# GpSimd's scaling of the second layout of x moved up in its queue, its factors stored in token order

## The chip, the cores and the metric

One core of one Trainium2 chip runs the kernel. The time is the device time of one execution in microseconds (us). Rows of the profile name the engines PE (TensorE, matrix products), PEld (its weight loads), DVE (VectorE), ACT (ScalarE), POOL (GpSimd) and SP (SyncE, which here only issues transfers; SPq and POOLq are issues on those queues).

## The reference, cut to what matters

x holds 64 sequences of 128 tokens with 256 features, ctx a context of the same shape.

```python
x = x + cross_attention(layernorm(x), ctx, ctx, Wq, bq, Wk, bk, Wv, bv, Wo, bo)   # 16 heads of 16
x = x + moe(layernorm(x), router, gating, up, down)                               # 8 experts, 512 wide

def layernorm(x):                       # eps 1e-5, no weights
    return (x - mean(x)) / sqrt(var(x) + eps)

def moe(x, ...):
    probs = softmax(x @ router)                         # 8 experts
    w, idx = top_k(probs, 2); w = softmax(w)            # two experts of each token
    y_e = (silu(x @ gating[e]) * (x @ up[e])) @ down[e]
    return sum of w_e * y_e over the two
```

All data are float32. The attention weights Wq are centred over their rows in the kernel, so that the first layernorm of x, as the queries need it, is a multiplication of x by one factor a token, rstd = (var + eps) ^ -0.5.

## The kernel before, in words

The kernel has two stages. In the first, attention and routing, 64 sequences are worked through in 16 groups of four (`GROUP`); `run_stage_a` calls each engine's `stage_a(g, ...)` for g = 0 to 15, and within it b = 0 to 3 runs over the sequences i = 4g + b. In the second, the tokens, sorted by expert in DRAM (`sorted_x`), go through the experts in units of 256 or 128 rows.

Every engine has its own queue, written by hand in program order; what crosses engines waits on a semaphore (`wait_ge`). Within a group the engines work at different sequences at one time. For sequence i TensorE forms the scores (L635), VectorE takes their maxima over keys (`row_maxes`, L1121, from PSUM, 128x2048 to 128x16), TensorE transposes the maxima (`swap_max`, L641), VectorE subtracts them from the queries (`take_max_off`, L1128) and TensorE forms the scores again, transposed (L649), for ScalarE's exponential. In the middle of that TensorE does work of neighbours: keys and queries of group g + 1 (L602), the product of the probabilities with the values of sequence i - 1 (L660), the output projection of i - 2.

The queries of group g + 1 come from xnT, which is x in its second layout (features on partitions, tokens along the row) times rstd. The steps towards xnT, all for group g + 1 during group g or shortly ahead of it, are these:

- VectorE forms var + eps (`first_eps`, L1104) in the last sequence of group g - 1; GpSimd takes the power (`root`, L468).
- SyncE stores the 128x4 factors in DRAM (`store_rstd`, L324), issues the key and query heads of the next sequence (`spread_keys`, `spread_queries`, L314), and when the store has landed (`s_rstd_out`) repeats the row of 512 factors over all partitions (`repeat_rstd`, L331, into `rstd_rep`); then it loads x's second layout (`load_xT`, L296), and every other sequence a piece of the expert weights (`load_weight`, L302), all through one queue.
- GpSimd multiplies (`scale_xT`, L488, 128x1024), in sequence b = 1, once xT and factors have landed and the queries of group g are done; TensorE's `queries(g + 1, 0)` in sequence b = 2 waits for it (`s_scaled`).

In DRAM the factors lie token by token, four sequences beside each other, so GpSimd reads the repeated row with a stride of four.

GpSimd has other work in its queue: `write_rows` (L496) scatters rows of 1,044 bytes, 128 at a time, into `sorted_x` for the group three before, two at b = 1 after the scores of that sequence and one more after the product L660 (`s_att`); `root2` (L472) is the power for the second layernorm of group g - 1; `keep_x` (L481, 128x1024) adds the output bias to x.

VectorE's queue at b = 1 ends with routing steps of group g - 2 (`route_second`, `route_third`, L1191 to L1201) and `keep_raw` (L1166, L1168). The next sequence, b = 2, begins with `second_shift` (L1116), which waits for `root2` (`s_rstd2`), and only behind it come the maxima of that sequence. `divide_by_sums` (L1139, L1142) and `turn_attn` (L1149) stand in each sequence.

Of the kernel before, what the change touches and what calls it, by code (L numbers as in the profile page):

```python
# [15 lines left out]
P = 128  # L16
SEQS, TOK, D = 64, 128, 256
HEADS, DK = 16, 16
EXPERTS, F = 8, 512
GROUP = 4  # L20
GROUPS = SEQS // GROUP
DC = D // P
# [48 lines left out]
def moe_attention(nc, x, ctxT, wq, bq, wk, bk, wv, bv, wo, bo, router, gating, up, down, xT, woT, out):  # L71
# [4 lines left out]
    with ExitStack() as ctx:  # L76
        def sb(name, shape, dt=fp32):
            return ctx.enter_context(nc.sbuf_tensor(name, shape, dt))

        def sem(name):  # L80
            return ctx.enter_context(nc.semaphore(name))
# [3 lines left out]
        rstd_rows = nc.dram_tensor("rstd_rows", (GROUPS, TOK * GROUP), fp32, kind="Internal").ap()  # L85
# [26 lines left out]
        var_eps, var_eps2, rstd, rstd2, shift1, shift2 = (  # L112
            sb(n, [P, GROUP]) for n in ("var_eps", "var_eps2", "rstd", "rstd2", "shift1", "shift2"))
        xn = sb("xn", [P, GROUP, D])
        xnT = sb("xnT", [P, DC, GROUP * TOK])
        rstd_rep = xn[:, 2:4].rearrange("p s d -> p (s d)")
# [15 lines left out]
        xT_sb = sb("xT_sb", [P, DC, GROUP * TOK])  # L132
# [92 lines left out]
        s_score, s_max, s_maxT, s_less = (sem(n) for n in ("scores_ready", "row_max_ready", "row_max_swapped", "queries_less_max"))  # L225
# [59 lines left out]
        def _(sp):  # L285
# [35 lines left out]

            def store_rstd(g):
                sp.wait_ge(s_rstd, g + 1)
                sp.dma_start(rstd_rows[g].rearrange("(t b) -> t b", b=GROUP), rstd[:],  # L324
                             allow_slow_non_contiguous=True).then_inc(s_rstd_out, 16)

            def repeat_rstd(g):
# [33 lines left out]
            def stage_a(g, u, far):  # L361
                for b in range(GROUP):
                    i = g * GROUP + b
                    nxt = g + 1 < GROUPS
                    if b == 0 and nxt and g > 0:
                        store_rstd(g + 1)
                    if i == 1:
                        load_xT(1)
                    if 0 < i < SEQS - 1:
                        spread_keys(i + 1)  # L370
                    if 0 < i < SEQS - 1:
                        spread_queries(i + 1)
                    if b == 0 and nxt and g > 0:
                        repeat_rstd(g + 1)
                        load_xT(g + 1)
                    if i == 1:
                        store_rstd(1)
                        repeat_rstd(1)
                    if b == 3 and far:
                        wait(sp, s_v, g * GROUP + GROUP)  # L380
                        load_ctx(g + 2, u)
                    if b == 1 and g > 0:
                        store_x1(g - 1)
                    if b == 2 and far:
                        wait(sp, s_ln, (g + 2) * LN_STEPS)
                        wait(sp, s_xbo, g + 2)
                        load_x(g + 2)
                    if i % 2 == 0 and 2 <= i < 2 + 2 * 3 * EXPERTS:
                        load_weight(i // 2 - 1)
# [43 lines left out]
        def _(pool):  # L433
# [32 lines left out]
            def root(g):  # L466
                wait(pool, s_ln, g * LN_STEPS + LN_STEPS)
                nc.gpsimd.tensor_tensor(rstd[:], var_eps[:], minus_half[:], ALU.pow).then_inc(s_rstd, 1)  # L468

            def root2(g):  # L470
                wait(pool, s_ln2, g + 1)
                nc.gpsimd.tensor_tensor(rstd2[:], var_eps2[:], minus_half[:], ALU.pow).then_inc(s_rstd2, 1)  # L472

            def keep_x(g, u):
                if g == 0:
                    wait(pool, s_norm, 1)
                if not isinstance(g, int) or g > 1:
                    wait(pool, s_x1, (g - 1) * GROUP)
                wait(pool, s_score, g * GROUP - 1)
                wait(pool, s_shift2, g - 1)  # L480
                nc.gpsimd.tensor_tensor(x_bo[:, u, :, 0:D], x_sb[:], bo_sb[:].unsqueeze(1).broadcast_to([P, GROUP, D]),  # L481
                                        ALU.add).then_inc(s_xbo, 1)

            def scale_xT(g):
                pool.wait_ge(s_piece, g * 4)
                pool.wait_ge(s_xT, (g + 1) * 16)
                pool.wait_ge(s_rstd_rep, g * 16)
                nc.gpsimd.tensor_tensor(xnT[:].rearrange("p c (b t) -> p c b t", t=TOK), xT_sb[:].rearrange("p c (b t) -> p c b t", t=TOK),  # L488
                                        rstd_rep.rearrange("p (t b) -> p b t", b=GROUP).unsqueeze(1).broadcast_to([P, DC, GROUP, TOK]),
                                        ALU.mult).then_inc(s_scaled, 1)  # L490

            def write_rows(g, part):
                wait(pool, s_route, g * ROUTE_STEPS + ROUTE_STEPS)
                pool.nop(nofuse=True)
                for i in part:
                    pool.indirect_dma_start(  # L496
                        out=sorted_x[:, :], out_offset=bass.IndirectOffsetOnAxis(ap=slots_now[:, g % 2, i:i + 1], axis=0),
                        in_=xn2[:, g % ROOMS, i % GROUP, :], in_offset=None).then_inc(s_rows_out[g % ROOMS], 16)

            def stage_a(g, u, core, prev, prev2, prev3, nxt, far):  # L500
                for b in range(GROUP):
                    i = g * GROUP + b
                    if b == 2 and nxt:
                        keep_x(g + 1, 1 - u)
                    if g >= 3:
                        pool.wait_ge(s_score, i + 1)
                        if b == 0 and g >= 4:
                            write_rows(g - 4, (6,))
                        if b == 1:
                            write_rows(g - 3, (0, 1))  # L510
                        if b == 3:
                            write_rows(g - 3, (4,))
                        pool.wait_ge(s_att, i)
                        if b == 0 and g >= 4:
                            write_rows(g - 4, (7,))
                        if b == 1:
                            write_rows(g - 3, (2,))
                        if b == 2:
                            write_rows(g - 3, (3,))
                        if b == 3:  # L520
                            write_rows(g - 3, (5,))
                    if b == 1 and prev:
                        root2(g - 1)
                    if b == 1 and nxt:
                        scale_xT(g + 1)
                    if b == 3 and far:
                        root(g + 2)

# [8 lines left out]
            for i in range(SPARE_TILES):  # L537
                pool.dma_start(sorted_x[SPARE + i * P:SPARE + (i + 1) * P, :], blank[:]).then_inc(s_blank, 16)
            pool.dma_start(out[TOKENS:TOKENS + P, :], blank[:, 0:D]).then_inc(s_blank, 16)
            run_stage_a(stage_a)  # L540
            pool.wait_ge(s_res, (GROUPS - 1) * 16)
            pool.wait_ge(s_blank, BLANKS * 16)
# [1050 lines left out]
```

## Time and profile before

| what | value |
|---|---|
| median of 3 runs | 1250.28 us (1247.09 to 1250.34) |
| profiled execution | 1250.89 us, its span 1248.9 us |
| TensorE busy | 1188.3 us, 95% of the span |
| VectorE busy | 688.6 us, 55% |
| ScalarE busy | 504.9 us, 40% |
| GpSimd busy | 471.0 us, 38% |
| mean granted clock of TensorE | 0.994 of full speed |

The span reaches from the first to the last instruction. The share of busy time is a mean over both stages. The first ends at about 545 us. A group there takes 30 to 34 us, by the distance of the scale L488 from one group to the next (265.68 and 297.64 us, for instance).

### The profile page before, as it was taken

How to read it: one execution, taken by the hardware profiler on the slowest of the kernel's cores; microseconds unless marked ns; L12 is line 12 of the kernel's file. 1: busy time of each engine (PE TensorE's matmuls, PEld its weight loads, DVE VectorE, ACT ScalarE, POOL GpSimd, SP SyncE). 2: the span in 40 equal slices, each digit the busy share in tenths (PEclk: the TensorE clock that was granted, in tenths of full speed). 3: DMA queues.
4: the chain of work that ended last, by engine and by line, in shares of the span. 5: the costliest groups of instructions: out<-in, count | busy, mean ns of one | idle time of the engine just before them, and what ended most of it. 6: DMA issues, size and time to landing. Idle time of an engine off the chain costs nothing.

```text
span 1248.9 us, 29993 instructions
## 1 busy us (share of the span) xinstructions
PE 1188.3 (95%) x10878; PEld 963.5 (77%) x10879; DVE 688.6 (55%) x1800; ACT 504.9 (40%) x806; POOL 471.0 (38%) x371
## 2 busy tenths in 40 slices
PE   8899899989989999899999999999999999999997
PEld 6666566666666666688888888888888888888997
DVE  3688888889989998854463222222222222222332
ACT  3355455555555555555422222222222222222442
POOL 3322444444444444225554432322222222222322
PEclk9999999999999999999999999999999999999999
DMA  6654555665665544334444433333333334333332
GB/s 173 140 155 135 165 165 160 175 175 179 180 174 173 167 138 134 92 61 99 80 77 77 79 52 51 51 51 51 51 51 51 51 50 53 52 51 43 52 51 37
DMA packets 180752, 125.01 MB, mean 100 GB/s; under 512 B 106241, under 2 KB 161793, under 8 KB 180641
## 3 DMA queue, kind: packets, MB, share of 16 engines
q1 hardware_dynamic: 153152, 85.37, 28.2%
q0 software_dynamic: 26400, 37.09, 17.2%
q8 instruction: 73, 1.20, 0.4%
q10 hardware_dynamic: 1088, 1.05, 0.3%
q14 instruction: 39, 0.31, 0.1%
HBM read 61.18 MB, written 45.49 MB: 85 GB/s over the span
## 4 chain that ended last, share of the span: by engine, by line
PE 58%; DVE 1%; DMA 1%; issue 0%; POOL 0%; ACT 0%; SPq 0%; POOLq 0%; DVEq 0%
PE banks L602 57%; DMA out<-x_sb,token 1%; DVE row_max L1121 0%; PE banks L635 0%; PE banks L660 0%; DMA heads<-qT 0%; PE banks L641 0%; PE banks L649 0%; DVE att_rows L1134 0%; DVE q_less L1128 0%; POOL out L549 0%; ACT qT L950 0%; DVE xnT L1351 0%; DVE x_sb L1477 0%; SPq L314 0%
## 5 line engine op out<-in xcount | busy, mean ns | idle before, releaser
L549 POOL DMA_INDIRECT out<-x_sb,token x135 | 210.5, 1560 | 415.0 <-DVE x_sb L1477 347.7
L1471 DVE TENSOR_TENSOR heads<-qT,banks 128x1024 f32<-128x1024 f32 (+1 forms) x75 | 83.6, 1115 | 339.9 <-PE banks L602 331.6
L968 ACT ACTIVATE qT<-banks 128x1024 f32<-128x1024 f32 (+1 forms) x75 | 70.4, 938 | 462.7 <-PE banks L602 443.1
L602 PE MATMUL banks<-down_sb,heads 128*128 x1080 | 245.5, 379 | 0.9 <-DVE heads L1471 0.9
L602 PE MATMUL banks<-xnT,kT 128*128 128x256 f32 (+1 forms) x1216 | 242.8, 357 | 0.6 <-DVE xnT L1351 0.6
L602 PE MATMUL banks<-xnT,probs 128*128 128x256 f32 (+1 forms) x1184 | 238.4, 359 | 0.0
L602 PEld LDWEIGHTS banks<-xnT,kT 128*128 128x128 f32 x1216 | 212.1, 190 | 25.9 <-issue 0.7
L602 PEld LDWEIGHTS banks<-xnT,probs 128*128 128x128 f32 x1184 | 208.4, 190 | 25.1
L602 PEld LDWEIGHTS banks<-down_sb,heads 128*128 128x128 f32 x1080 | 204.0, 190 | 28.2 <-issue 1.1
L496 POOL DMA_INDIRECT sorted_x<-xn,slots_now x128 | 125.5, 980 | 236.3 <-PE banks L660 84.8
L1121 DVE TENSOR_REDUCE row_max<-banks 128x16 f32<-128x2048 f32 x64 | 146.5, 2290 | 26.4 <-PE banks L635 24.9
L962 ACT ACTIVATE probs<-banks 128x512 f32<-128x512 f32 (+1 forms) x192 | 128.1, 740 | 45.9 <-PE banks L649 45.9
L1477 DVE TENSOR_SCALAR x_sb<-banks,weight 128x256 f32<-128x256 f32 x135 | 59.8, 480 | 123.5 <-PE banks L602 108.1
L649 PEld LDWEIGHTS banks<-q_less,heads 32*128 32x128 f32 x2048 | 64.3, 190 | 35.8 <-issue 27.4
L635 PE MATMUL banks<-heads 32*128 32x128 f32 x2048 | 71.7, 275 | 9.8 <-DMA heads<-qT 8.6
L649 PE MATMUL banks<-q_less,heads 32*128 32x128 f32 x2048 | 76.5, 286 | 2.6 <-DVE q_less L1128 2.6
L635 PEld LDWEIGHTS banks<-heads 32*128 32x128 f32 x2048 | 64.1, 187 | 14.7 <-issue 14.4
L602 PE MATMUL banks<-wo_sb,attnT 128*128 128x265 f32 x256 | 74.1, 412 | 1.1
L660 PEld LDWEIGHTS banks<-probs,v_aug 128*32 128x32 f32 x2048 | 52.0, 109 | 27.6 <-issue 27.0
L660 PE MATMUL banks<-probs,v_aug 128*32 128x128 f32 x2048 | 69.2, 276 | 0.0
L602 PE MATMUL banks<-xnT,wq_sb 128*128 128x512 f32 (+1 forms) x136 | 65.1, 607 | 3.9 <-issue 3.0
L602 PE MATMUL banks<-wv_sb,ctxT_sb 128*128 128x256 f32 x256 | 65.9, 380 | 0.4 <-ACT probs L962 0.4
(191 smaller groups left out, 1231.3 us busy)
## 6 DMA issues: line engine op xcount, KB each, us to landing
xn<-sorted_x SPq DMA_DIRECT2D x240, 64.0 KB
x_sb<-in_x SPq DMA_DIRECT2D x16, 512.0 KB, 4.3
ctxT_sb<-in_ctx SPq DMA_DIRECT2D x16, 512.0 KB
heads<-kT SPq DMA_DIRECT2D x128, 64.0 KB
heads<-qT SPq DMA_DIRECT2D x128, 64.0 KB
xT_sb<-in_xT SPq DMA_DIRECT2D x16, 512.0 KB
out<-x SPq DMA_DIRECT2D x16, 512.0 KB
gate_sb<-_L_ffn_kernel_gating_EDF SPq DMA_DIRECT2D x8, 512.0 KB
```

Source lines behind the costliest of these rows:

```text
L496: pool.indirect_dma_start(out=sorted_x[:, :], out_offset=bass.IndirectOffsetOnAxis(ap=slots_now[:, g % 2, i:i + 1], axis=0), in_=xn2[:, g ...
L549: pool.indirect_dma_start(out=out[:, :], out_offset=bass.IndirectOffsetOnAxis(ap=token[:, v, h:h + 1], axis=0), in_=ys[:, 2 * u + h, :], i ...
L602: last = nc.tensor.matmul(dst, lhsT, rhs, start=(i == 0), stop=(i == len(pairs) - 1))
L635: last = nc.tensor.matmul(score_banks(i)[:, j, c * TOK:(c + 1) * TOK], q_heads[strip(j), i % 2, c, :], k_heads[strip(j), i % 2, c, :], sta ...
L649: last = nc.tensor.matmul(score_banks(i)[:, j, c * TOK:(c + 1) * TOK], k_heads[strip(j), i % 2, c, :], q_less[strip(j), c, :], start=True, ...
L660: last = nc.tensor.matmul(bank[32 * j:32 * j + 32, q * TOK:(q + 1) * TOK], v_aug[:, i % 3, 4 * q + j, :], probs[:, j, c, :], start=True, s ...
L962: nc.scalar.activation(probs[:, j:j + n].rearrange("p j h t -> p j (h t)"), score_banks(i)[:, j:j + n], ACT.Exp, scale=DK ** -0.5).then_in ...
L968: nc.scalar.activation(gatedT[:, 0:w * F], all_banks[:, 1024 * place:1024 * place + w * F], ACT.Silu).then_inc(s_silu, 1)
L1121: nc.vector.reduce_max(row_max[:].rearrange("p (j r a) -> p j r a", r=16, a=2)[:, :, 0:4, 1], score_banks(i).rearrange("p j (h t) -> p j h ...
L1471: nc.vector.tensor_tensor(fusedT[:, u, 0:w * F], gatedT[:, 0:w * F], gate_up[:, 1024:1024 + w * F], ALU.mult).then_inc(s_fuse, 1)
L1477: last = nc.vector.tensor_scalar(ys[:, 2 * u + h, :], work[:, 0, h * D:(h + 1) * D], weight[:, v, h:h + 1], None, ALU.mult)
```

## The change

The store writes the 512 factors sequence by sequence: DRAM position 128 b + t in place of 4 t + b. GpSimd's multiplication then reads the repeated row with stride one and needs no four-dimensional form. `scale_xT` is called at the beginning of b = 1, ahead of GpSimd's wait for the scores, its row writes and `root2`, in place of behind them, and has a wait of its own for the scores of sequence 4g + 1 (`s_score` at 4(g + 1) - 2). SyncE's and VectorE's queues keep their order.

```diff
@@ def store_rstd(g):
-                sp.dma_start(rstd_rows[g].rearrange("(t b) -> t b", b=GROUP), rstd[:],
+                sp.dma_start(rstd_rows[g].rearrange("(b t) -> t b", t=TOK), rstd[:],
                              allow_slow_non_contiguous=True).then_inc(s_rstd_out, 16)
@@ def scale_xT(g):
                 pool.wait_ge(s_rstd_rep, g * 16)
-                nc.gpsimd.tensor_tensor(xnT[:].rearrange("p c (b t) -> p c b t", t=TOK), xT_sb[:].rearrange("p c (b t) -> p c b t", t=TOK),
-                                        rstd_rep.rearrange("p (t b) -> p b t", b=GROUP).unsqueeze(1).broadcast_to([P, DC, GROUP, TOK]),
+                pool.wait_ge(s_score, g * 4 - 2)
+                nc.gpsimd.tensor_tensor(xnT[:], xT_sb[:], rstd_rep.unsqueeze(1).broadcast_to([P, DC, GROUP * TOK]),
                                         ALU.mult).then_inc(s_scaled, 1)
@@ def stage_a (GpSimd)
                     i = g * GROUP + b
+                    if b == 1 and nxt:
+                        scale_xT(g + 1)
                     if b == 2 and nxt:
                         keep_x(g + 1, 1 - u)
...
                     if b == 1 and prev:
                         root2(g - 1)
-                    if b == 1 and nxt:
-                        scale_xT(g + 1)
```

## Rows read from the trace of the kernel before

**Rows 1.** Busy time by stage: us, busy of each engine, PEclk, DMA share, GB/s.

```profile
0.00:545.00 545.00, 491.37 (x7408) 344.53 (x7410) 455.20 (x1168) 278.90 (x563) 227.75 (x203) 0.99 0.55 156
```

**Rows 2.** Waits: who waited for whom, us in total, times, longest.

```profile
PE banks L641 <- DVE row_max L1121: 26.1, 19, 2.4
...
SPq L331 <- DMA rstd_rows<-rstd: 7.8, 5, 5.0
```

**Rows 3.** Timeline of group 7 across engines: start, us, instruction, idle before it.

```profile
250.24 1.04 POOL L468 TENSOR_TENSOR rstd<-var_eps,minus_half 128x4 f32<-128x4 f32 x1 [0.73 <-DVE var_eps L1104]
251.30 0.34 SPq L324 DMA_DIRECT2D rstd_rows<-rstd  x1
254.25 0.53 SPq L331 DMA_DIRECT2D xn<-rstd_rows  x1
257.68 1.07 PE L635 MATMUL banks<-heads 32*128 32x128 f32 x32
260.85 0.96 POOL L496 DMA_INDIRECT sorted_x<-xn,slots_now  x1 [0.30 <-issue]
264.39 1.30 POOL L472 TENSOR_TENSOR rstd<-var_eps,minus_half 128x4 f32<-128x4 f32 x1
265.68 2.88 POOL L488 TENSOR_TENSOR xnT<-xT_sb,xn 128x1024 f32<-128x1024 f32 x1
265.77 2.83 DVE L1198 TENSOR_TENSOR tied<-rest,second 128x32 f32<-128x32 f32 x1
269.73 2.29 DVE L1121 TENSOR_REDUCE row_max<-banks 128x16 f32<-128x2048 f32 x1
272.07 0.33 PE L641 MATMUL banks<-ident,row_max 128*128 128x128 f32 x1 [2.19 <-DVE row_max L1121]
272.51 1.04 POOL L496 DMA_INDIRECT sorted_x<-xn,slots_now  x1 [0.17 <-issue]
```

**Rows 4.** Single lines: duration ns min/median/max, first and last start.

```profile
L488 POOL TENSOR_TENSOR xnT<-xT_sb,xn x15: 2843/2866/2977, 41.6 to 490.7; 128x1024 f32<-128x1024 f32 x15
L481 POOL TENSOR_TENSOR x_bo<-x_sb,bo_sb x16: 2342/2357/2532, 17.3 to 495.0; 128x1024 f32<-128x1024 f32 x16
L1198 DVE TENSOR_TENSOR tied<-rest,second x16: 191/2808/2845, 101.7 to 610.9; 128x32 f32<-128x32 f32 x16
L331 SPq DMA_DIRECT2D xn<-rstd_rows x15: 338/518/528, 36.1 to 480.2; - x15
```

**Rows 5.** Timeline of TensorE: the transposes of third sequences, groups 1, 2, 3, 14.

```profile
74.06 0.33 PE L641 MATMUL banks<-ident,row_max 128*128 128x128 f32 x1 [0.63 <-DVE row_max L1121]
...
105.33 0.33 PE L641 MATMUL banks<-ident,row_max 128*128 128x128 f32 x1 [1.84 <-DVE row_max L1121]
...
137.82 0.33 PE L641 MATMUL banks<-ident,row_max 128*128 128x128 f32 x1 [2.39 <-DVE row_max L1121]
...
497.11 0.47 PE L641 MATMUL banks<-ident,row_max 128*128 128x128 f32 x1 [2.39 <-DVE row_max L1121]
```

**Rows 6.** Busy time by stretch, behind the idle of group 3.

```profile
138.00:142.00 4.00, 4.00 (x22) 1.74 (x25) 3.20 (x12) 0.67 (x1) 1.11 (x2) 0.57 0.54 155
```

**Rows 7.** Timeline of group 0, VectorE and GpSimd.

```profile
41.50 0.75 DVE L1128 TENSOR_TENSOR q_less<-heads,banks 128x256 f32<-128x256 f32 x2 [1.01 <-PE banks L695]
41.56 2.85 POOL L488 TENSOR_TENSOR xnT<-xT_sb,xn 128x1024 f32<-128x1024 f32 x1 [6.55 <-DMA xn<-rstd_rows]
43.52 1.18 DVE L1142 TENSOR_TENSOR attn<-att_rows,inv_sum 128x256 f32<-128x256 f32 x1
```

**Rows 8.** Busy time by stretch, from the repeat's first data in group 7.

```profile
255.40:260.40 5.00, 5.00 (x76) 3.60 (x74) 4.59 (x20) 2.80 (x5) 1.78 (x2) 1.00 0.93 174
```

**Rows 9.** Timeline of SyncE's issues at the start: the bias loads.

```profile
1.85 0.46 SPq L341 DMA_DIRECT2D bk_sb<-in_L_xattn_bk  x1
2.35 0.54 SPq L341 DMA_DIRECT2D bq_sb<-in_L_xattn_bq  x1
```

**Rows 10.** DMA issues: count, KB each, us from issue to landing.

```profile
bk_sb<-in_L_xattn_bk SPq DMA_DIRECT2D x1, 1.0 KB, 5.6
bq_sb<-in_L_xattn_bq SPq DMA_DIRECT2D x1, 1.0 KB, 5.6
```

## The prediction

> **What bounds the kernel now.** I read the busy time by stage first. In the attention stage, the first 545 us, TensorE is busy 491 us and VectorE 455 [rows 1]; the expert stage behind it is TensorE alone and the change does not touch it. So only idle time of TensorE before 545 us can be won. The list of waits says who causes it: TensorE's transpose of the row maxima (L641) waited 26.1 us for VectorE's maxima (L1121) in 19 waits [rows 2].
>
> The timeline of one group shows where [rows 3]. GpSimd writes rows (L496), takes the power for the second norm (L472, 264.39) and only then scales xT (L488, 265.68 to 268.56). VectorE's 128x32 comparison L1198 starts 0.09 us later and takes 2.83 us. Over the kernel it takes 2.81 in the middle and 0.19 at least [rows 4]: it reads both inputs from SBUF and stands still until GpSimd's instruction is done. It sits in VectorE's queue ahead of the third sequence's maxima, which start at 269.73, and TensorE idles 2.19 us before 272.07. This wait recurs at the third sequence in groups 1 to 14, in 13 of them visibly: 0.6 to 2.4 us each, 22.9 us together (groups 1, 2, 3 and 14 stand in [rows 5]); the other 3.2 us of the 26.1 lie elsewhere. It costs more than itself at times: after the idle 2.39 us at 137.82, TensorE's granted clock averaged 0.57 over 4 us [rows 5, 6], that is mostly the lower of its levels, 1.2 instead of 2.4 GHz. 4 x 0.43 = 1.7 us are lost that way; four idles (2.26 to 2.39 us) were followed by such a dip, some of the same size were not.
>
> **What the change takes away.** The scale moves ahead of the three row writes and the power, to just behind the second sequence's scores. What runs on VectorE there is the maximum from PSUM, then differences and sums with one input in PSUM. In group 0 the scale already ran so: q_less (41.50, 0.75 us for two) was not stretched beside L488 (41.56), while L1142, with two inputs in SBUF, took 1.18 us [rows 7]. So L1198 falls back to 0.19 and VectorE is at the third maximum 2.64 us earlier. The scale itself should shrink: with the factors read at stride one it has the shape of L481, also 128x1024, which takes 2.36 us against 2.87 [rows 4]. The bounds are 2.36 and 2.87; I take 2.36, as L481 differs from the new form by nothing that the rows show.
>
> **What is late next.** The scale now stands in front of what it stood behind. The third maximum waits for second_shift, which waits for the power L472, and L472 is queued on GpSimd behind scale and row writes. So the start of the scale decides, and that is no longer GpSimd's order but the landing of xT. SyncE issues the repeat of the factors at 254.25 and xT behind it [rows 3]. Together they are 786 kB. From 255.4 to 260.4 the engines moved 174 x 5 = 870 kB [rows 8], of which 134 kB are a row write (128 rows of 1,044 B); the rest of the 786 follows by about 260.6. With some 1 us to the signal (a 2 KB store needs nearly 3 us from issue to release [rows 3], and I put a good third of that behind the data) xT is there at 261.6, 7.3 us after the repeat's issue. Groups differ in what else is queued; I take 7.0 as the mean, 6 to 8 as ends. The second scores are done at 258.75, so the new wait on them does not bind.
>
> Now the sum, from the repeat's issue to the third maximum, as a mean of groups 3 to 14. Before: issue to scale 10.8 us (9.5 to 11.7 in the twelve; the first and last of fifteen are in [rows 4]), and 4.05 from the scale's start to the maximum (265.68 to 269.73): 14.85. After: 7.0 to landing, 0.15 to start, 2.36 scale, then 0.17 + 1.04 for the first row write behind an elementwise instruction (272.51), twice 0.30 + 0.96 for the others (260.85), 0.05, 1.04 for the power when VectorE leaves it alone (as the like L468 at 250.24), 0.2 to shift and maximum: 14.5. So the stall mostly changes its cause: VectorE waits for GpSimd's power in place of the port. The gain is 0.3 us a group, 3.6 in twelve. Groups with a late scale before (11.7) gain over 1 us, those with an early one (9.5) lose about 1.
>
> Groups 1 and 2 have no row writes. There the wait mostly goes: 0.63 wholly, and of 1.84 [rows 5] about 0.9, since the scale will meet L1142 and the power comes behind it: 1.5. Group 0 waits for the factors themselves and gains 0.5 from the shorter scale, which the store below takes back.
>
> **The store.** It now writes 512 runs of 4 B where it wrote 128 of 16 B, and SyncE's repeat waits for its landing. The cover is what SyncE issues between, 251.30 to 254.25; it is nearly used up, since SyncE already waited 7.8 us there in five groups, one of them 5.0 [rows 2]. The nearest rows for 4 B runs are the bias loads: two of 256 runs, issued 0.50 us apart, land 5.6 us after issue each [rows 9, 10], so 256 runs cost 0.5 us at most, and 384 more 0.75. Below, nothing. These are reads; a write could cost double, 1.5, my upper end. Issue itself goes from 0.34 to about 0.46 us. I take 0.45 where SyncE waits already and less where it has slack, 0.3 on average: 12 x 0.3 = 3.6 us, which eats the gain of the twelve groups. xT, expert weights and the heads of the third sequence, queued behind, move by as much, which is inside the same wait and not paid twice.
>
> Against this rows read stand two sentences of the Trainium skill. "DMA: Bandwidth & Descriptors", section "Specifications", puts the smallest transfer at line rate at 512 B and says that below it the engine reads, modifies and writes; its section "Rules for kernel authors" has a strided last dimension become one descriptor per element. By them the price would be at the upper end: see the second rival. No run here shows a 4 B write yet.
>
> **Clock.** With idles of 0.9 and 1.3 us in place of 2.39 in groups 4 and 14 (their scale was late), two of the four dips should go: 2 x 1.7 = 3.4. Groups 3 and 5 keep idles above 2 us.
>
> Sum: 3.6 - 3.6 + 1.5 + 3.4 = 4.9 us. The profiled execution took 1250.89 us (span 1248.9 and 2.0 around it); the median of the runs is 1250.28, 0.6 below it and inside their scatter, so the same difference is taken from that: 1245.4.
>
> **Rivals.** First, the cure is whole: xT lands some 2 us sooner than I read, since the row writes no longer share the DMA engines with it, and the power is done before VectorE asks. Then all 22.9 us and the four dips (6.9) go: about 1221. For it speaks that the DMA share is 0.93 in that stretch [rows 8]; against it, that most of the 870 kB are the loads themselves. Chance 0.08.
>
> Second, slower: the 4 B writes to memory land late, and the store paces the loop repeat, xT, scale, power, maximum, with no slack left. At 1.5 us a group the bill is 12 x 1.5 = 18 against 3.6 + 1.5, with no dip won: 1250 + 13 = 1263; at 1.0 it is 12 - 5 = 7, 1257. It decides from a delay of 0.4 to 0.7 us on, by whether dips go. For it speaks that SyncE has no reserve at this wait, against it the 0.5 us bound of the bias loads. If the scale stays at 2.87 too, 6.1 more come on top. Chance 0.28.
>
> Third, nothing: GpSimd's chain simply takes the stall's place in all groups, dips stay: 1250 - 1.5, 1247 to 1253. That the shared port blocks VectorE earlier instead (L1177, L1186 ahead of the second maximum) ends at the same time; it needs xT some 2 us sooner, against the bytes of [rows 8]. Chance 0.24.
>
> **How the numbers follow.** The forecast, 1240 to 1247, has 0.40. What a measurement can tell from none is about 0.3%, 3.75 us, so 1246.5 divides faster from same. Faster: 0.08 + 0.37 = 0.45. Same: 0.24 and the forecast's upper edge 0.03, 0.27. Slower 0.28. The range leaves out the whole cure and the tail of the second rival: 1236 to 1259; the forecast's own is 1240 to 1247.
>
> **What would show it.** L1198 at 0.19 us; the scale at 2.36; the start of L488 set by the landing of xT or the factors; then VectorE idle before L1116 or GpSimd's L472 ending about 7 us behind the start of L488, and TensorE's wait for L1121 still 15 to 22 us, spread otherwise. If SyncE's wait in front of L331 grows by more than 0.7 us a group the second rival is right. If L472 is done long before L1116 and the wait at L641 is under 8 us, my reading of the landing or of the chain is wrong.

## The result: 9.4% slower, and the profile after

The changed kernel takes 1370.87 us in the median of 10 runs (1361.79 to 1373.04), against 1250.95 us for the kernel before in the same comparison: a ratio of 1.0941, 95% interval 1.0914 to 1.0967. The forecast was 1245.4 with a range of 1236 to 1259; it was wrong in sign and the time is far outside the range. The profiled execution took 1370.26 us, its span 1368.3; the mean granted clock fell from 0.994 to 0.953. The expert stage behind it, from VectorE's first L1471 to the end, takes 703 us in both (545.8 to 1248.9 before, 665.1 to 1368.3 after), so what follows is all in the attention stage. L488 is L489 in the kernel after, the other lines keep their numbers.

First the busy time by stage, in the columns of [rows 1], then the page's slices of granted clock in tenths:

```profile
0.00:545.00 545.00, 448.48 (x5934) 310.83 (x5936) 341.06 (x929) 219.66 (x450) 177.16 (x167) 0.90 0.53 133
...
PEclk9899998999888988999999999999999999999999
```

In the 545 us that held the whole stage before, TensorE does 5,934 products in place of 7,408, is idle for 97 us in place of 54, and the clock is 0.90 in place of 0.99. Who is waited for stands in the list of waits after (us in total, times, longest):

```profile
POOL xnT L489 <- DMA xT_sb<-in_xT: 192.9, 14, 18.2
PE banks L635 <- DMA heads<-qT: 73.3, 20, 6.9
DVE shift L1116 <- POOL rstd L472: 18.7, 12, 3.1
PE banks L635 <- issue: 10.4, 34, 1.2
PE banks L641 <- DVE row_max L1121: 4.7, 5, 2.3
SPq L331 <- DMA rstd_rows<-rstd: 87.3, 13, 11.9
```

Two lines answer to [rows 2]. TensorE's wait for the row maxima, 26.1 us before, is down to 4.7. SyncE's wait for the store of the factors, 7.8 us before, is 87.3. And a wait is large that the prediction did not look at: TensorE at the scores, L635, for the query heads. It was 8.6 us before and is 73.3. The line of before is this:

```profile
PE banks L635 <- DMA heads<-qT: 8.6, 11, 2.3
```

The timeline of group 7 shows how the two belong together. These are the rows that answer to [rows 3] (in square brackets the idle time before an instruction, and what ended it):

```profile
301.56 0.37 SPq L324 DMA_DIRECT2D rstd_rows<-rstd  x1
302.03 1.11 SPq L314 DMA_DIRECT2D heads<-kT  x2
303.24 1.18 SPq L314 DMA_DIRECT2D heads<-qT  x2
311.57 0.34 SPq L331 DMA_DIRECT2D xn<-rstd_rows  x1
312.01 0.52 SPq L296 DMA_DIRECT2D xT_sb<-in_xT  x1
312.80 2.09 PE L635 MATMUL banks<-heads 32*128 32x128 f32 x32 [4.61 <-DMA heads<-qT]
318.35 2.36 POOL L489 TENSOR_TENSOR xnT<-xT_sb,xn 128x1024 f32<-128x1024 f32 x1 [11.43 <-DMA xT_sb<-in_xT]
322.33 0.19 DVE L1198 TENSOR_TENSOR tied<-rest,second 128x32 f32<-128x32 f32 x1
322.90 0.49 PE L635 MATMUL banks<-heads 32*128 32x128 f32 x4 [0.34 <-issue]
324.41 1.05 POOL L472 TENSOR_TENSOR rstd<-var_eps,minus_half 128x4 f32<-128x4 f32 x1
325.50 0.16 DVE L1116 SCALAR_TENSOR_TENSOR shift<-x_sum,rstd 128x4 f32<-128x4 f32 x1 [1.84 <-POOL rstd L472]
```

From the issue of the store to that of the repeat it is 10.0 us (301.56 to 311.57); before it was 2.95 [rows 3]. The heads of the second sequence are issued between the two, at the same distance from the store as before, and they too arrive only when the store is through: the scores start at 312.80. The chain of waits has this transfer as one step:

```profile
303.82 8.84 DMA heads<-qT
```

In this group the issue of the heads takes no longer than before (1.11 and 1.18 us) and their bytes are the same. That it is the store that holds them is so far a reading of the order of events; `side_store` below tests it. The 32 scores themselves then take 2.09 us where they took 1.07, and the granted clock of the 4 us behind the idle (columns of [rows 1]) is mostly that of the lower level, 1.2 GHz:

```profile
312.80:316.80 4.00, 4.00 (x39) 3.44 (x40) 1.80 (x1) 0.00 (x0) 0.00 (x0) 0.61 0.84 193
```

The bill, from the pages: the span grew by 119.4 us. TensorE's idle time grew by 63.0 of them (60.6 before, 1248.9 less 1188.3 busy; 123.6 after, 1368.3 less 1244.7), and the same 10,878 products took 56.4 us longer. In the idle time stand 64.7 us more of waiting for heads (73.3 - 8.6), 10.2 more at L635 for "issue" (10.4, before 0.2) and 21.4 less for the row maxima. The longer products go with the lower clock, and in part with scores that come in pieces (L635 at 322.90 above). By the clock (1 - 0.953) x 1368.3 = 64.3 us are missing against 0.006 x 1248.9 = 7.5, 56.8 more; this is an upper bound on what it cost, as TensorE is not busy throughout.

### The profile page after: what moved, and what is told of

The parts are those of the page before. It is cut to its first block, busy times and chain, and to the rows that moved or that the text cites. A ratio compares the mean times of both kernels' runs of the same rounds, so it can differ in the third digit from the quotient of the medians.

```text
span 1368.3 us, 30008 instructions
## 1 busy us (share of the span) xinstructions
PE 1244.7 (91%) x10878; PEld 1001.8 (73%) x10879; DVE 660.2 (48%) x1800; ACT 503.2 (37%) x806; POOL 461.6 (34%) x371
## 4 chain that ended last, share of the span: by engine, by line
PE 78%; DMA 10%; DVE 3%; issue 3%; SPq 2%; POOL 2%; another core or an unknown queue 1%; ACT 0%; DVEq 0%; POOLq 0%
PE banks L602 65%; DMA heads<-qT 9%; PE banks L635 5%; PE banks L660 3%; PE banks L649 3%; SPq L314 2%; POOL rstd L468 1%; PE banks L641 1%; DVE row_max L1121 1%; DVE att_rows L1134 1%; DMA ctxT_sb<-in_ctx 1%; PE banks L689 1%; DVE q_less L1128 1%; DMA out<-x_sb,token 1%
## 5 line engine op out<-in xcount | busy, mean ns | idle before, releaser
L1471 DVE TENSOR_TENSOR heads<-qT,banks 128x1024 f32<-128x1024 f32 (+1 forms) x75 | 83.6, 1115 | 340.3 <-PE banks L602 332.0
L635 PE MATMUL banks<-heads 32*128 32x128 f32 x2048 | 99.5, 312 | 85.0 <-DMA heads<-qT 73.3
L635 PEld LDWEIGHTS banks<-heads 32*128 32x128 f32 x2048 | 83.7, 214 | 98.4 <-issue 97.6
L489 POOL TENSOR_TENSOR xnT<-xT_sb,xn 128x1024 f32<-128x1024 f32 x15 | 35.4, 2360 | 208.2 <-DMA xT_sb<-in_xT 192.9
L602 PE MATMUL banks<-wo_sb,attnT 128*128 128x265 f32 x256 | 89.7, 481 | 1.9 <-ACT probs L962 0.9
L1128 DVE TENSOR_TENSOR q_less<-heads,banks 128x256 f32<-128x256 f32 x128 | 48.2, 418 | 62.7 <-PE banks L641 38.7
L602 PE MATMUL banks<-wv_sb,ctxT_sb 128*128 128x256 f32 x256 | 75.3, 422 | 0.4 <-ACT probs L962 0.4
```

The source lines that it names most:

```text
L602: last = nc.tensor.matmul(dst, lhsT, rhs, start=(i == 0), stop=(i == len(pairs) - 1))
L635: last = nc.tensor.matmul(score_banks(i)[:, j, c * TOK:(c + 1) * TOK], q_heads[strip(j), i % 2, c, :], k_heads[strip(j), i % 2, c, :], sta ...
L1128: nc.vector.tensor_tensor(q_less[:, c:c + 2, :], q_heads[:, i % 2, c:c + 2, :], bank[:, 0:TOK].unsqueeze(1).broadcast_to([P, 2, TOK]), ALU ...
L1471: nc.vector.tensor_tensor(fusedT[:, u, 0:w * F], gatedT[:, 0:w * F], gate_up[:, 1024:1024 + w * F], ALU.mult).then_inc(s_fuse, 1)
```

## Experiments

### One part alone, twice

`order_only` moves the scale and keeps the old store and its stride-four read:

```diff
+                    if b == 1 and nxt:
+                        scale_xT(g + 1)          # with the new wait on s_score
...
-                    if b == 1 and nxt:
-                        scale_xT(g + 1)
```

> The scale stands first at b = 1 as in the change, but the store keeps its 128 runs of 16 B and the scale its stride of four. Theory S (the store of 512 runs of 4 B carries the whole loss): the 117 us are gone, 1246 to 1256 us; by my sum the chain from landing to third maximum with a scale of 2.87 us is 0.2 us a group longer than before, two clock dips go, groups 1 and 2 win 1 us. TensorE's waits at L641 for L1121 stay between 15 and 25 us. Theory O (the new place of the scale in GpSimd's queue costs it, by the chain of row writes and power behind it): 1340 to 1375 us.

`store_only` leaves the scale where it was and has the new store and the stride-one read:

```diff
-  sp.dma_start(rstd_rows[g].rearrange("(t b) -> t b", b=GROUP), rstd[:],
+  sp.dma_start(rstd_rows[g].rearrange("(b t) -> t b", t=TOK), rstd[:],
```

> The new store and the read at stride one, the scale at its old place. Theory S: 1360 to 1385 us, SyncE's wait ahead of the repeat (L331) 80 us or more as in the changed kernel, L488 at 2.36 us. Theory O: 1245 to 1255 us.

Measured on one chip beside 1248.35 us: the order alone 1263.84 us, ratio 1.0124 (1.0092 to 1.0156); the store alone 1324.29, ratio 1.0584 (1.0536 to 1.0631). So the store carries the larger part, 76 us. But the order alone is not free either: it loses 15.5 us, more than the theory that puts all on the store allows for, and far less than the other one says.

The waits of `store_only` show the store's pattern without the order:

```profile
PE banks L634 <- DMA heads<-qT: 60.2, 21, 5.7
PE banks L640 <- DVE row_max L1120: 17.7, 17, 1.8
SPq L331 <- DMA rstd_rows<-rstd: 67.9, 11, 11.8
```

### Is it the store's own lateness, or what stands behind it?

`side_store` is the kernel before, with a second store of the same factors in the new form, right behind the real one, to a DRAM row that nobody reads. What SyncE waits for is still the old store; only GpSimd's next power, a group later, waits for the second one.

```diff
+  sp.dma_start(rstd_side[g].rearrange("(b t) -> t b", t=TOK), rstd[:],
+               allow_slow_non_contiguous=True).then_inc(s_side, 16)
```

> The kernel before plus a second store of the same factors, 512 runs of 4 B to a DRAM row that nobody reads, issued behind the real store; only GpSimd's next power and the kernel's end wait for it. Theory Q (the 4 B writes block what is queued behind them on the DMA engines, the heads of the second sequence above all): 1340 to 1380 us, though SyncE's wait ahead of L331 can stay near 8 us. Theory W (only SyncE's wait for the landing costs): 1250 to 1258 us.

1375.10 us, ratio 1.0996 (1.0959 to 1.1033). Nobody needs these bytes in the loop, and yet the kernel is 127 us slower, with the wait for the heads as in after:

```profile
PE banks L642 <- DMA heads<-qT: 103.1, 20, 7.9
PE banks L648 <- DVE row_max L1128: 26.3, 18, 2.3
SPq L336 <- DMA rstd_rows<-rstd: 56.2, 8, 9.7
```

The old wait for the maxima is untouched (26.3) and the wait for heads comes on top. But SyncE's wait for the old store did not stay near 8 us: it is 56.2, in eight groups, though that store is issued ahead of the new one. So SyncE's waiting is not out of play by the total alone. Single groups settle it. In one of them the stores are issued at 429.99 and 430.38 and the repeat at 433.41, 3.42 us behind the first, as early as before; SyncE waited for nothing, and yet TensorE idled for heads that were issued at 430.91 to 433.30:

```profile
443.84 2.09 PE L642 MATMUL banks<-heads 32*128 32x128 f32 x32 [6.98 <-DMA heads<-qT]
```

The same holds at 78.49 (7.02 us idle, repeat 3.41 behind the store) and 156.40 (5.82 us, repeat 4.56 behind). TensorE's idle time grew by 95.5 us in all (60.6 to 156.1), and 94.5 of these are the wait for heads. The price is therefore not that one consumer waits for one small store. The store holds up transfers issued behind it, for 127 / 15 = 8.5 us of kernel time a group. GpSimd's own queue is not spared: up to 671 us, the end of the attention stage, its transfers took 13.2% of the 16 DMA engines' time for 15.03 MB; in `side_spaced` below 8.0% up to 553 us for 15.09 MB, that is half the time for the same bytes.

### What makes such a store slow

`probe` is the kernel before with 21 stores behind its end, each waited for before the next, three of each of seven forms, in one execution. The loaded part of the kernel is over by then.

```diff
+ for gap, width, cols in ((0,4,1), (0,1,4), (16,1,4), (128,1,4), (0,1,1), (0,4,4), (0,16,4)):
+     for _ in range(3):
+         sp.dma_start(dst, blank[...]).then_inc(s_probe, 16); n += 16
+         sp.wait_ge(s_probe, n)
```

> The kernel before with 21 stores at its very end, each waited for before the next is issued, from issue to issue read as the price of one: three each of (1) 128 runs of 16 B side by side, (2) 512 runs of 4 B side by side as in the change, (3) 512 of 4 B 64 B apart, (4) 512 of 4 B 512 B apart, (5) 128 of 4 B side by side, (6) 512 of 16 B side by side, (7) 512 of 64 B side by side. Theory N (the number of runs is what costs): (2), (3), (4), (6), (7) alike, 6 to 10 us, and (1), (5) alike, near 2. Theory L (many small writes into the same stretch of memory cost): (2) 6 to 10 us, (3) and (4) near (1), (7) near (1). Theory B (a 4 B write costs even alone, by being partial): (2), (3), (4) alike and above (6) and (7). Theory C (nothing of it in a quiet queue, only beside other traffic): all 2 to 3 us.

Time from one issue to the next, from the starts in the timeline of SyncE's queue (start, us, instruction), each the store and the wait for it; of the second and the fourth form two issues stand here:

```profile
1252.48 0.38 SPq L439 DMA_DIRECT2D probe<-blank  x1
1261.04 0.37 SPq L439 DMA_DIRECT2D probe<-blank  x1
...
1286.79 0.36 SPq L439 DMA_DIRECT2D probe<-blank  x1
1288.61 0.36 SPq L439 DMA_DIRECT2D probe<-blank  x1
```

| store | us, three times |
|---|---|
| 128 runs of 16 B, side by side (the old form) | 1.4, 1.8, 1.9 |
| 512 runs of 4 B, side by side (the new form) | 8.6, 9.4, 9.6 |
| 512 runs of 4 B, 64 B apart | 2.6, 2.1, 2.0 |
| 512 runs of 4 B, 512 B apart | 1.8, 1.9, 1.8 |
| 128 runs of 4 B, side by side | 7.3, 8.5, 8.5 |
| 512 runs of 16 B, side by side | 3.1, 3.0, 3.0 |
| 512 runs of 64 B, side by side | 1.8, 1.8, 1.8 |

Not the count of runs: 512 of them, apart, cost about what the old store costs, and 128 side by side nearly what 512 do. Not their size alone: 4 B each costs 1.8 us or 9. Of the seven forms only the two with 4 B writes next to each other in memory are slow. Nor is it a fixed price of each write: (8.5 - 1.8) / 128 is 52 ns, but (9.2 - 1.8) / 512 only 14. Four times the writes fill 2 KB of memory in place of 512 B; that parts of it are worked off beside each other, each one write after another, would fit both rows, but no run shows it.

Nor do the DMA engines show the time. The first slow store is issued at 1252.48. All its 528 packets lie in the 1.42 us behind that, as the 528 of the form 512 B apart do behind 1286.79, and from 1253.90 to the next issue at 1261.04 there is not one. The slow store is late between its last packet and its signal, where a DMA share shows nothing.

The Trainium skill, "DMA: Bandwidth & Descriptors", section "Specifications", has transfers under 512 B read, modified and written. The direction agrees with the second row of the table; the third and fourth, with the same 4 B, show that size alone does not set the price. Reads and writes of the same place over and over might look like this, but no run shows what happens behind the packets.

### The same in the loaded kernel

`side_spaced` is `side_store` with the 512 unread runs 512 B apart.

```diff
+  sp.dma_start(rstd_side[g].rearrange("(b t j) -> t b j", t=TOK, j=128)[:, :, 0], rstd[:],
+               allow_slow_non_contiguous=True).then_inc(s_side, 16)
```

> As side_store, the second store's 512 runs of 4 B now 512 B apart. Theory L (small writes into the same stretch of memory queue up behind each other and hold the DMA engines): the loss goes, 1248 to 1260 us. Theory N (512 runs of 4 B hold them wherever they go): 1340 us or more.

1257.48 us beside 1252.71, ratio 1.0039 (1.0012 to 1.0066). The same bytes, packets (188,671 in both pages) and issues, laid out apart, cost 5 us in place of 127. That settles that the layout in memory makes the store's price in the loaded kernel.

### Why the order alone loses: the power

In `order_only` the chain is the one that was predicted: TensorE waits less for the maxima (14.4 us in place of 26.1), and VectorE waits for GpSimd's power behind the row writes. `power_early` takes that wait away: the power comes right behind the scale.

```diff
  # order_only, and:
+                    if b == 1 and prev and nxt:
+                        root2(g - 1)             # ahead of the three row writes
...
-                    if b == 1 and prev:
+                    if b == 1 and prev and not nxt:
                         root2(g - 1)
```

> As order_only, and the power for the second norm (L472) is taken just behind the scale, ahead of the three row writes. If my reading of the chain holds (third maximum waits for GpSimd's power behind scale and row writes), the power is done 3.4 us sooner, the third maximum waits for nothing of GpSimd's, the 22.9 us of waits at L641 mostly go and the clock dips with them: 1221 to 1232 us. If that chain is not what holds the third maximum, the time is that of order_only within 4 us.

1256.27 us, ratio 1.0055 (1.0016 to 1.0093): 7.6 us less than `order_only`, where the chain had promised 1221 to 1232. The wait for the power is gone, and another has taken its place. First the waits of `order_only`, then of `power_early`:

```profile
DVE shift L1117 <- POOL rstd L472: 21.5, 12, 2.2
PE banks L642 <- DVE row_max L1122: 14.4, 19, 2.2
PE banks L636 <- issue: 8.4, 34, 0.4
```

```profile
DVE row_max L1124 <- PE banks L638: 38.0, 28, 5.0
PE banks L644 <- DVE row_max L1124: 18.0, 23, 1.7
PE banks L638 <- issue: 4.6, 20, 0.3
```

With the shift in time, VectorE's maxima wait for the scores (38.0 us; `order_only` has 24.0 there). And the scores wait for "issue", that is for nothing the profile shows. The timeline of `order_only` has what that looks like:

```profile
297.08 0.62 PE L636 MATMUL banks<-heads 32*128 32x128 f32 x15
297.95 0.50 PE L636 MATMUL banks<-heads 32*128 32x128 f32 x4 [0.25 <-issue]
297.98 0.97 POOL L497 DMA_INDIRECT sorted_x<-xn,slots_now  x1 [0.30 <-issue]
298.69 0.49 PE L636 MATMUL banks<-heads 32*128 32x128 f32 x4 [0.24 <-issue]
299.26 0.96 POOL L497 DMA_INDIRECT sorted_x<-xn,slots_now  x1 [0.30 <-issue]
299.42 0.50 PE L636 MATMUL banks<-heads 32*128 32x128 f32 x3 [0.24 <-issue]
300.13 0.52 PE L636 MATMUL banks<-heads 32*128 32x128 f32 x6 [0.21 <-issue]
300.24 1.04 POOL L472 TENSOR_TENSOR rstd<-var_eps,minus_half 128x4 f32<-128x4 f32 x1
```

The 32 scores, 1.07 us in one piece before [rows 3], begin with 15 in a row and then go three to six at a time, one piece every 0.73 us, while GpSimd issues its row writes back to back behind the scale. They take 3.6 us. The granted clock is 1.00 in these 3.6 us and 0.57 in the 4 us behind them (300.68 to 304.68). The mean granted clock is 0.986 (before 0.994); (1 - 0.986) x 1260.5 = 17.6 us against 7.5 is up to 10 of the 15.5 us lost. The pages say the same from the other side: TensorE's idle time falls, from 60.6 us to 50.2 (1260.5 less 1210.3 busy), and the same 10,878 products take 22.0 us longer, 14.6 of them at the scores (71.7 us busy before, 86.3 here).

### Row writes ahead of the scale

While xT is on its way GpSimd idles, 11.3 us at the longest in `order_only`. `rows_first` puts the two row writes that are ready into that time, then the scale, the power, and the third row write. Store and stride are the old ones.

```diff
                         if b == 1:
+                            if nxt:               # behind two row writes
+                                scale_xT(g + 1)
+                                root2(g - 1)
+                                pool.wait_ge(s_att, i)
                             write_rows(g - 3, (2,))
```

> The store as before (128 runs of 16 B), and GpSimd's order at b = 1 from group 3 on: two row writes, then the scale (stride of four), then the power for the second norm, then the third row write. Two theories on why order_only and power_early came out slower than before although the comparison L1198 no longer stands still. Theory R (three row writes back to back behind the scale starve TensorE of instructions, seen as steps of 0.73 us in its matmuls): the steps go, the third maximum waits for nothing of GpSimd's, 1222 to 1238 us. Theory T (TensorE without its idle at the third sequence runs into the instruction supply whatever GpSimd does): the steps stay, 1248 to 1262 us.

1223.42 us beside 1248.18, ratio 0.9802 (0.9780 to 0.9824): some 2% faster than the kernel before, and in the range of theory R. Its timeline of one group, then its waits:

```profile
273.36 0.96 POOL L496 DMA_INDIRECT sorted_x<-xn,slots_now  x1 [3.01 <-DVE tied L1189]
274.62 0.96 POOL L496 DMA_INDIRECT sorted_x<-xn,slots_now  x1 [0.30 <-DMA xT_sb<-in_xT]
275.97 2.87 POOL L488 TENSOR_TENSOR xnT<-xT_sb,xn 128x1024 f32<-128x1024 f32 x1 [0.38 <-issue]
278.95 1.04 POOL L472 TENSOR_TENSOR rstd<-var_eps,minus_half 128x4 f32<-128x4 f32 x1
279.61 1.07 PE L640 MATMUL banks<-heads 32*128 32x128 f32 x32
280.48 0.19 DVE L1203 TENSOR_TENSOR tied<-rest,second 128x32 f32<-128x32 f32 x1
```

```profile
PE banks L640 <- issue: 0.7, 2, 0.4
PE banks L646 <- DVE row_max L1126: 8.4, 16, 1.4
```

The scale is done before VectorE comes to its comparison (L1203 here, 0.19 us), the power before the shift, and the scores run in one piece again. The granted clock is 0.999. This is the whole cure that the first rival priced at 1221, by another way.

### How many row writes in a row

`two_rows` is `power_early` with one of the three row writes moved to the next sequence.

```diff
-                        if b == 1:
+                        if b == 1 and not nxt:
                             write_rows(g - 3, (2,))
                         if b == 2:
-                            write_rows(g - 3, (3,))
+                            write_rows(g - 3, (2, 3) if nxt else (3,))
```

> As power_early (scale, power, then row writes), with the third row write moved behind keep_x of the next sequence, so that two stand back to back and not three. Theory K (three in a row are one too many; two in a row as in the kernel before do no harm): the 0.73 us steps of TensorE go, 1222 to 1235 us. Theory M (row writes at this moment, behind the scale beside the third sequence's scores, starve TensorE, whatever their number): steps in most groups, 1240 to 1258 us.

1243.52 us beside 1252.71, ratio 0.9924 (0.9895 to 0.9952). That is in the range of theory M, that row writes behind the scale cost whatever their number, and outside that of theory K. TensorE's wait for issue at the scores falls (4.6 us in `power_early`), but not to nothing:

```profile
PE banks L638 <- issue: 3.5, 14, 0.3
```

By this wait the five kernels stand in order: before 0.2 us, `rows_first` 0.7, `two_rows` 3.5, `power_early` 4.6, `order_only` 8.4; by time four of them do too (1223, 1244, 1256, 1264), before (1250) apart, which loses at the maxima instead. TensorE's busy time at the scores goes nearly the same way: 71.7, 71.5, 79.8, 79.0, 86.3 us. That row writes behind the scale go with stepping scores is shown by moving them. Why TensorE's instructions then come in small pieces is not. The page of `order_only` lists a DMA queue of instructions (73 packets, 1.20 MB); that TensorE waits for these beside the row writes is an argument only, and no crowding of the DMA engines shows: in the 3.6 us of the pieces they are 23% busy, and not at all from 297 to 298 us, where the first break stands. The cause stays open.

### The new store in the best order

`rows_first_small` is `rows_first` with the new store and the stride-one read.

> The order of rows_first with the change's store (512 runs of 4 B side by side) and read at stride one. Theory A (the store costs about the same 76 us in any order of GpSimd's, and the rest of the change's 122 us is the steps of TensorE's instructions and row writes held up behind a scale that waits for a late xT): 1290 to 1320 us, no steps, GpSimd's row writes not late. Theory D (a late xT ahead of the power is what costs the rest, as here the scale still stands ahead of the power): 1335 to 1375 us.

1336.18 us, ratio 1.0651 (1.0609 to 1.0693): the store costs 113 us here. The theory of the lower range, that the store costs the same 76 us in any order, falls. The time is at the lower edge of theory D's range, but its mechanism, the power late behind a late scale, does not show: VectorE's shift waits for GpSimd's power L472 once, 0.5 us. TensorE waits for the heads:

```profile
PE banks L639 <- DMA heads<-qT: 72.5, 22, 6.4
PE banks L645 <- DVE row_max L1125: 2.3, 3, 1.4
SPq L331 <- DMA rstd_rows<-rstd: 89.3, 13, 12.7
```

So 113 us with this order, 107 with that of the change (1370.87 - 1263.84), 76 with the old one, where 8 us of the wait for the maxima are absorbed (17.7 in place of 26.1). The first two are differences between comparisons, whose times of the kernel before lie up to 4 us apart. What the rest of the difference to 76 is stays open. And 35 us (1370.87 - 1336.18) are the order of the change against the best one, under the new store.

## Why the prediction was wrong, point by point

**The store: the step that failed.** "I take 0.45 where SyncE waits already and less where it has slack, 0.3 on average." Measured, the store's landing holds SyncE 7.1 us longer in group 7 (10.0 less 2.95), and SyncE's wait grew by (87.3 - 7.8) / 15 = 5.3 us a group. The upper end, 1.5, is too small by a factor of nearly five in that group, of 3.5 in SyncE's mean wait. Two choices led there. The rows of the bias loads are reads from DRAM, and a read of 256 small runs says nothing of small writes next to each other: the bound of 0.5 us was not a bound of the thing priced. And the sum treated the store as one wait of one consumer. "xT, expert weights and the heads of the third sequence, queued behind, move by as much, which is inside the same wait and not paid twice": it was not those but the heads of the second sequence, issued between store and repeat, that I had counted as the cover. They stand behind the store as well, and TensorE stops for them: 73.3 us in place of 8.6. `side_store`, where nobody in the loop needs the new store, loses 127 us that way.

**The second rival** had the cause, 4 B writes of this store that land late, and its sign to look for, over 0.7 us a group at L331, came true sevenfold. Its price, 1257 to 1263, was worked out from the same 1.5 us, so it failed with it; and its path, repeat, xT, scale, power, maximum, is not the one that cost: TensorE's wait for the maxima fell to 4.7 us, and the loss stands at the heads. Nothing in the range covered what came.

**The order: half right.** L1198 fell to 0.19 us, as said. The start of the scale is set by the landing of xT (192.9 us of waits in fourteen groups), as said. VectorE then waits for the power behind the row writes (18.7 us in 12 groups), as said. The two lengths are right too, in groups 3 to 14: from the repeat's issue to the scale 7.2 us in the mean of `order_only` (5.8 to 8.1; 7.0 was taken), from the scale's start to VectorE's shift 7.2 in the kernel after (7.15 to 7.29), as 2.36 + 1.21 + 2.52 + 0.05 + 1.04 said. "So the stall mostly changes its cause" came true for the maxima. What failed is the end, 0.3 us a group won: alone, the order lost 15.5 us. TensorE's idle time fell by 10.4 us, more than the 3.6 + 1.5 of the forecast, but the same products took 22.0 us longer, for which the sum had no term. Part is the scores' stepping (14.6 us at the scores), which no row of before shows. Part is the clock, where I expected two dips fewer: up to 10 us more, and the two parts can overlap.

**The scale at stride one** takes 2.36 us, as taken. It is the one part of the change that does what it should, and it is worth 0.5 us a group off the path.

**The first rival**, the whole cure at 1221, was called unlikely as the loads take the time they take. That stands: xT did not land sooner than the 7.0 us taken. `rows_first` reaches 1223 by using the time until it lands.

## What to carry to other kernels

Price a small store by what is queued behind it, not by who waits for it; and bound a write by rows of writes, of the same run length and the same distance in memory. If a layout needs single elements side by side in DRAM, turn them on the chip or leave the stride to the reader: the stride-four read costs 0.5 us a group here, the store that avoids it 5 to 8. When an instruction moves ahead in a queue to a place where it must wait for a transfer, put what was ready there in front of it.

## What was not expected of the hardware

- 128 writes of 4 B side by side in DRAM take 7.3 to 8.5 us, 512 of them 8.6 to 9.6; 512 that are 64 B apart take 2.0 to 2.6, 512 B apart 1.8 to 1.9. In `probe` the packets are through in the first 1.4 us. Heads issued behind such a store arrive late (TensorE idles for them 60 to 103 us a run in the four kernels with such a store, 8.6 before), and GpSimd's queue takes twice the packet time for the same bytes.
- TensorE's scores came in pieces of three to six every 0.73 us, with no wait that the profile shows, beside three indirect stores in a row of GpSimd (8.4 us of such waits in 34 places, 0.2 before), while the DMA engines were 23% busy.
- An idle of 4.6 us ahead of the scores is followed by a granted clock of 0.61 over 4 us, and with 20 waits for the heads (73.3 us together) the mean of the first 545 us is 0.90.
